# Other engines and another order at the end of the second attention, one register load per expert tile, row pairs

## What was changed

The loops stop at sequence 31, and what follows the last unit is written out as a tail of its own on every engine, with the steps of batches 6 and 7 (SIX, SEVEN) in another order. In the tail VectorE takes from GpSimd the low parts of heads and rows, gain and residual of batch 7 (row by row, as ScalarE delivers the rows one by one), the selection, the multiplication and the running count. The rows of batches 6 and 7 are turned by TensorE into two banks and copied by ScalarE and VectorE; before, four DMA transposes did it. In the experts, the register with a tile's expert is loaded once per tile (in the middle of `rise` of the tile before); before, it was loaded ahead of `rise` and again ahead of `fall`. A tile's rows lie as consecutive pairs in a partition.

```diff
-    ROUTED = 14
+    LATE = BATCHES - 2
+    SIX, SEVEN = LATE, LATE + 1
@@ gpsimd
+        def tail():
+            number_rows(SIX)
+            for q in range(2, 2 * BATCH):
+                send(LATE - 1, q)
+            differ(SIX)
+            out_scale(SEVEN)
+            for q in range(2):
+                send(SIX, q)
+            x_scale(SEVEN)
+            for q in range(2, 2 * BATCH):
+                send(SIX, q)
+            number_rows(SEVEN)
+            for q in range(2 * BATCH):
+                if q == 6:
+                    differ(SEVEN)
+                send(SEVEN, q)
@@ tensor
+        def turn_rows(k):
+            u = k % 2
+            pe.wait_ge(pay_lo, k + 1)
+            pe.wait_ge(t_lo, UNITS)
+            pe.wait_ge(exped_l, UNITS)
+            for i in range(2):
+                for c in range(BATCH):
+                    last = pe.matmul(turned_rows[i][:, c], pay[:, u, 0, c, D * i:D * i + D], w.identh[:], start=True, stop=True)
+                last.then_inc(rows_turned, 1)
...
+        def tail():
+            mix_values(*unit(UNITS - 1))
+            project(B - 2)
+            turn_rows(SIX)
+            choose(SIX)
+            project(B - 1)
+            number(SIX)
+            turn_rows(SEVEN)
+            choose(SEVEN)
+            number(SEVEN)
@@ scalar
+        def rows_high(k):
+            act.wait_ge(rows_turned, 2 * (k - LATE) + 1)
+            act.wait_ge(gated, k - 1)
+            act.activation(rows_t[:, k % 2, :, 0], turned_rows[0], ACT.Copy).then_inc(rows_hi, 1)
@@ vector
+        def rows_low(k):
+            u = k % 2
+            dve.wait_ge(pay_hi, k + 1)
+            dve.tensor_tensor(pay[:, u, 0, :, D:2 * D], normed_x, pay[:, u, 0, :, 0:D], ALU.subtract).then_inc(pay_lo, 1)
...
+        def residuals(k):
+            def one(t):
+                i = t % BATCH
+                dve.wait_ge(scaled, k + i + 1)
+                dve.tensor_tensor(w.X[:, t], zn[:, i], w.X[:, t], ALU.add).then_inc(summed, 1)
+            dve.wait_ge(biased, k + 1)
+            for t in range(BATCH * k, BATCH * k + BATCH):
+                i = t % BATCH
+                dve.wait_ge(out_normed, k + i + 1)
+                dve.tensor_tensor(zn[:, i], zn[:, i], w.gain1[:], ALU.mult).then_inc(scaled, 1)
+                if i:
+                    one(t - 1)
+            one(BATCH * k + BATCH - 1)
...
+        def route(k):
+            turned_low(k)
+            if k == SIX:
+                statistics(B - 2)
+                aggregate(B - 2)
+            top_two(k)
+            which(k)
+            compare(k)
+            select(k)
+            if k == SIX:
+                statistics(B - 1)
+                aggregate(B - 1)
+            tallies(k)
+            find(k)
+            multiply(k)
+            places(k)
+            count_up(k)
+
+        def tail():
+            rows_low(SIX)
+            normalise(*unit(UNITS - 1))
+            heads_low(B - 1, 1)
+            route(SIX)
+            residuals(SEVEN)
+            statistics_x(SEVEN)
+            aggregate_x(SEVEN)
+            shares(SIX)
+            rows_low(SEVEN)
+            route(SEVEN)
@@ experts, sync
-            sp.dma_start(rows[:, n % RX], w.tokens[bass.ds(row, T), :].rearrange("(r p) c -> p r c", p=S)).then_inc(rows_in[n % RX], 16)
+            sp.dma_start(rows[:, n % RX], w.tokens[bass.ds(row, T), :].rearrange("(p r) c -> p r c", p=S)).then_inc(rows_in[n % RX], 16)
@@ experts, tensor
-        def rise(n, first):
+        def rise(n):
+            first = firsts[n]
...
             for dst, i in ((h1[n % 2], 0), (h2[n % 2], 1)):
+                if i == 1 and n + 1 < TILES:
+                    firsts[n + 1] = expert(n + 1)
...
-        def fall(n, first):
+        def fall(n):
+            first = firsts.pop(n)
...
             if n < TILES:
-                rise(n, expert(n))
+                rise(n)
             if n >= LAG:
-                fall(n - LAG, expert(n - LAG))
+                fall(n - LAG)
```

More of the change, by code:

```diff
@@ L1167, in attention1 @@
     (xchain, pchain, out_scaled, x_scaled, rows_in, gated, topped, indexed, compared, diffed, gexped, onced, inverted, selected, ranked,
-     rank_read, multiplied, placed, tallied, counted_up, pay_hi, pay_lo, numbered, padded, counted) = (
+     rank_read, multiplied, placed, tallied, counted_up, pay_hi, pay_lo, numbered, padded, counted, rows_turned, rows_hi, rows_lo) = (
         m.sem(n) for n in ("xchain", "pchain", "out_scaled", "x_scaled", "rows_in", "gated", "topped", "indexed", "compared", "diffed",
                            "gexped", "onced", "inverted", "selected", "ranked", "rank_read", "multiplied", "placed", "tallied",
-                           "counted_up", "pay_hi", "pay_lo", "numbered", "padded", "counted"))
+                           "counted_up", "pay_hi", "pay_lo", "numbered", "padded", "counted", "rows_turned", "rows_hi", "rows_lo"))
     sent = w.sent
@@ L1181, in attention1 @@
     t_bank = bank[0][:, :].rearrange("p (h s) -> p h s", s=S)
+    turned_rows = [bank[i][:, :].rearrange("p (c s) -> p c s", s=S) for i in (0, 3)]
     score = [bank[1 + i][:, 0:2 * KV].rearrange("p (h k) -> p h k", k=KV) for i in range(2)]
@@ L1209, in sequences @@
     def sequences(body):
-        for b in range(B + ROUTED):
+        for b in range(B):
             body(b)
@@ L1269, in x_scale, with number_rows @@
             row_scale(1, w.mv[:, batch(k), 1], w.mv[:, batch(k), 0], EPS).then_inc(x_scaled, 1)
-        def fill(k):
+        def number_rows(k):
+            u = k % 2
+            if k >= 2:
+                pool.wait_ge(sent[u], 16 * 2 * BATCH * (k // 2))
+                pool.wait_ge(doubled[u], 16 * (k // 2))
+            pool.iota(pay[:, u].bitcast(INT32)[:, :, :, D:D + 1].rearrange("p i c o -> p i (c o)"),
+                      pattern=[[1, 2], [2 * S, BATCH]], base=2 * S * BATCH * k, channel_multiplier=2).then_inc(numbered, 1)
+        def rows_low(k):
             u = k % 2
             pool.wait_ge(pay_hi, k + 1)
-            pool.iota(pay[:, u].bitcast(INT32)[:, :, :, D:D + 1].rearrange("p i c o -> p i (c o)"),
-                      pattern=[[1, 2], [2 * S, BATCH]], base=2 * S * BATCH * k, channel_multiplier=2).then_inc(numbered, 1)
             pool.tensor_tensor(pay[:, u, 0, :, D:2 * D], normed_x, pay[:, u, 0, :, 0:D], ALU.subtract).then_inc(pay_lo, 1)
@@ L1341, in body @@
                 if k is not None and g == 2:
-                    fill(k)
+                    number_rows(k)
+                    rows_low(k)
                 k = ending(b, 9)
@@ L1362, in gpsimd @@
         sequences(body)
+        tail()
     def sync(sp):
@@ L1379, in rows, with double @@
                 sp.dma_start_transpose(rows_t[:, u, c], pay[:, u, 0, c, 0:2 * D]).then_inc(turned_x[u], 16)
+        def double(k):
+            u = k % 2
+            sp.wait_ge(pay_lo, k + 1)
             if k >= 2:
@@ L1384, in body @@
         def body(t):
[L1385 to L1389, removed]
+            if t >= 2:
+                sp.wait_ge(projected, t - 1)
+            for half in range(2):
+                heads(t, half)
             k = ending(t, 7)
-            if k is not None:
+            if k is not None and k < LATE:
                 rows(k)
+                double(k)
         sequences(body)
+        for k in (SIX, SEVEN):
+            double(k)
     def tensor(pe):
@@ L1466, in project @@
                 pe.wait_ge(rank_read, k + 1)
+            if t == B - 1:
+                pe.wait_ge(topped, 2 * SIX + 1)
             for i in range(H // 2):
@@ L1470, in project @@
             last.then_inc(projected, 1)
+        def turn_rows(k):
+            u = k % 2
+            pe.wait_ge(pay_lo, k + 1)
[5 more added lines that the diff above has]
+                last.then_inc(rows_turned, 1)
         def choose(k):
             u = k % 2
-            pe.wait_ge(turned_x[u], 16 * BATCH * (k // 2 + 1))
-            pe.wait_ge(out_copied, min(BATCH * k + 8, B))
+            if k < LATE:
+                pe.wait_ge(turned_x[u], 16 * BATCH * (k // 2 + 1))
+                pe.wait_ge(out_copied, BATCH * k + 8)
+            else:
+                pe.wait_ge(rows_hi, k - LATE + 1)
+                pe.wait_ge(rows_lo, k - LATE + 1)
+                pe.wait_ge(out_copied, B - 1 if k == SIX else B)
             if k:
@@ L1506, in body @@
                     scores(*unit(n + 1))
-                if 1 <= n <= UNITS:
+                if n:
                     mix_values(*unit(n - 1))
@@ L1510, in body @@
                     values(*unit(n + VALUES_AHEAD))
-                if 2 <= b < B + 2 and g == 1:
+                if 2 <= b and g == 1:
                     project(b - 2)
@@ L1580, in out_norm @@
                                       scale=rstd[:, 0, i:i + 1])
-            last.then_inc(out_normed, 1)
+                if k == SEVEN:
+                    last.then_inc(out_normed, 1)
+            if k < SEVEN:
+                last.then_inc(out_normed, 1)
         def normalise_x(k):
```

(65 more changed lines are left out.)

## What the kernel has to compute

```python
x = x + tanh(g_xattn[0]) * attention0(layernorm(x), ctx, ctx)
x = x + tanh(g_ffn[0]) * feed_forward0(layernorm(x))
x = x + tanh(g_xattn[1]) * attention1(ctx, layernorm(x), mask)   # 16 heads of 64, out @ Wout, then a layer norm
x = x + tanh(g_ffn[1]) * experts(layernorm(x))

def experts(x):                        # E = 8 experts, each row of x goes to 2
    gate = einsum('bsd,ed->bse', x, Wg)
    top_v, top_i = top_k(gate, 2)
    probs = softmax(top_v)
    for e in range(8):
        w_e = sum(probs * (top_i == e))
        h1, h2 = x @ W1[e].T, x @ W2[e].T
        out += (h1 * sigmoid(h1) * h2) @ W3[e].T * w_e
    return out
```

## Where the time went without the edit

| | |
|---|---|
| median of three runs | 1308.46 us |
| the profiled execution, its own time | 1310.83 us |
| its span | 1308.7 us |
| TensorE busy | 1035.4 us (79%) |
| VectorE busy | 878.0 us (67%) |
| ScalarE busy | 876.3 us (67%) |
| GpSimd busy | 879.7 us (67%) |
| mean granted clock of TensorE | 0.854 |

### Its profile

The page is one execution under the profiler, slowest core; times in us unless marked ns, Lnnn a source line. Parts: engine busy times, 40 slices in busy tenths (PEclk is TensorE's granted clock), DMA queues, the critical chain, the costliest instruction groups (busy, mean ns, idle before and its releaser), DMA issues.

```text
span 1308.7 us, 36650 instructions
## 1 busy us (share of the span) xinstructions
PE 1035.4 (79%) x13473; PEld 815.3 (62%) x13473; DVE 878.0 (67%) x2479; ACT 876.3 (67%) x1830; POOL 879.7 (67%) x994
## 2 busy tenths in 40 slices
PE   0569899994887459999999999999999981288860
PEld 0445677772544248888887878788787860266640
DVE  5789788885886966666675667767666741266645
ACT  0559899982664548888887878878887861166540
POOL 1170799993676737768778788788878886357661
PEclk9859555556998579999999999999999985599995
DMA  9995000000222001111211322131212211222216
GB/s 219 255 284 123 8 16 15 17 17 5 38 44 49 1 1 30 31 34 27 50 33 39 47 37 57 32 62 34 51 39 39 55 34 50 79 67 78 81 35 193
DMA packets 188834, 78.67 MB, mean 60 GB/s; under 512 B 118463, under 2 KB 184938, under 8 KB 188667
## 3 DMA queue, kind: packets, MB, share of 16 engines
q1 hardware_dynamic: 168859, 62.23, 22.1%
q0 software_dynamic: 4544, 8.67, 2.2%
q10 hardware_dynamic: 15264, 5.51, 1.7%
HBM read 19.54 MB, written 30.47 MB: 38 GB/s over the span
## 4 chain that ended last, share of the span: by engine, by line
PE 46%; POOL 7%; issue 4%; DVE 3%; another core or an unknown queue 2%; DMA 1%; ACT 1%; SPq 1%; POOLq 0%; ACTq 0%; DVEq 0%
PE bank L1399 11%; PE bank L1445 6%; PE bank L1893 4%; PE bank L1431 4%; PE bank L1427 4%; PE bank L1428 4%; PE bank L1429 4%; PE bank L1469 3%; PE bank L1416 3%; PE bank L1905 2%; POOL tokens L1317 2%; DVE X L1988 1%; POOL attention_pl_l L1223 1%; POOL attention_pl_c L1223 1%
## 5 line engine op out<-in xcount | busy, mean ns | idle before, releaser
L1661 DVE TENSOR_REDUCE attention_negmax<-bank 128x2 f16<-128x410 f32 x256 | 137.8, 580 | 152.6 <-PE bank L1416 152.1
L1223 POOL TENSOR_TENSOR attention_pl_l<-attention_probs_l,attention_ph_l 128x512 f16<-128x512 f32 x128 | 148.4, 1159 | 89.6 <-ACT attention_ph_l L1544 86.9
L636 POOL TENSOR_TENSOR attention_probs_l<-attention_probs,attention_probs_h 77x512 f16<-77x512 f32 x128 | 145.3, 1152 | 52.8 <-ACT attention_probs_h L718 48.6
L1223 POOL TENSOR_TENSOR attention_pl_c<-attention_probs_c,attention_ph_c 77x512 f16<-77x512 f32 x128 | 147.7, 1154 | 0.0
L2010 POOL DMA_INDIRECT outputs<-layer_kv x78 | 86.7, 1112 | 65.5 <-ACT layer_kv L1946 35.5
L1431 PEld LDWEIGHTS bank<-identh,attention_negmax 128*128 128x128 f16 (+1 forms) x1024 | 83.7, 107 | 56.3 <-issue 1.0
L1399 PE MATMUL bank<-layer_kv,ah 128*128 128x128 f16 x1024 | 108.4, 220 | 11.9 <-PEq L2123 11.8
L1445 PE MATMUL bank<-attention_vh_l,attention_ph_l 128*128 128x65 f16 x512 | 95.8, 195 | 17.9 <-POOL attention_pl_c L1223 17.9
L1399 PE MATMUL bank<-v1h,layer_kv 128*128 128x256 f16 (+1 forms) x512 | 105.8, 274 | 1.5 <-DVE attention_vl_c L1668 1.5
L1655 DVE SCALAR_TENSOR_TENSOR attention_tl<-bank,attention_th 128x512 f16<-128x512 f32 x128 | 87.8, 686 | 24.3 <-ACT attention_th L1535 24.3
L1544 ACT ACTIVATE attention_probs_l<-bank 128x512 f32<-128x512 f32 x128 | 76.2, 596 | 37.0 <-PE bank L1431 35.6
(11 more groups left out here) (370 smaller groups left out, 4089.0 us busy)
## 6 DMA issues: line engine op xcount, KB each, us to landing
tokens<-blank SPq DMA_DIRECT2D x1, 18360.0 KB, 71.0
layer_kv<-tokens SPq DMA_DIRECT2D x39, 136.0 KB
ctx<-outputs SPq DMA_DIRECT2D x8, 512.0 KB, 5.7
X<-in_x SPq DMA_DIRECT2D x4, 512.0 KB, 9.3
attention_pay<-attention_pay SPq DMA_DIRECT2D x8, 256.0 KB
out<-X ACTq DMA_DIRECT2D x8, 256.0 KB, 4.6
attention_turned_h<-attention_heads_h SPq DMA_TRANSPOSE x96, 2.2
attention_turned_l<-attention_heads_l SPq DMA_TRANSPOSE x96, 2.4
```

Of the source, the lines that this page charges most:

```text
L636: pool.tensor_tensor(probs_l[:, n % SLOTS], probs[:, n % 2], probs_h[:, n % SLOTS], ALU.subtract).then_inc(p_split, 1)
L1223: last = pool.tensor_tensor(low[:, g % 2], whole[:, g % 2], high[:, g % 2], ALU.subtract)
L1661: last = dve.tensor_reduce(negmax[:, g, 2 * i:2 * i + 2], score[i], AX.X, ALU.max, negate=True)
```

## Measured

New time over old: 0.9983, so close to no change.

The kernel after takes 1307.39 us (median of 20 runs, 1304.03 to 1310.5), the kernel before in the same session 1309.62 us: a ratio of 0.9983, with a 95% interval of 0.9976 to 0.9991. That is 0.17% or 2.2 us less, where 17 us less were forecast. The profiled execution took 1307.17 us, its span is 1305.4 us.

What follows compares the result with a forecast made beforehand. The prediction saw a chain of small dependent steps bounding the attention's end, and possibly the result scatter limiting the 39 expert tiles. 12 to 14 us plus 4 us gave 17 us less: likeliest 1291 us, range 1279 to 1299.

Steps and rivals of the forecast that it cites:

- the price of the expert tiles: Second stage, the 39 expert tiles: 4 us won, with half as many packets for the row loads included.
- The attention's end gets 12 to 14 us shorter: End of the second attention, up to the first expert tile's load: reordered tail steps save 12 to 14 us.
- the low parts: Attention's end, last batch: low parts on VectorE no longer wait for GpSimd's sends, some 2 us won.
- From the low parts to the products of the gates: Attention's end: TensorE turning and copies, about 2 us, replace 6.6 us with four DMA transposes; 4.5 us less.
- From the output scale to the row scale: Attention's end, last batch: bias, gain and residual row by row on VectorE, not two 1.26 us blocks; about 2 us.
- The last batch's output scale no longer waits for the gates of the batch before: Attention's end, ahead of the last row scale: this wait goes, about 4 us won.
- A faster TensorE gains 0.3 us per tile: Expert tiles: TensorE loses 27.3 us in 40 gaps before products whose register load goes; perhaps 0.3 us a tile.
- another core or an unknown queue: Expert tiles from 1235 us: ScalarE's 4.5 us waits for no engine, most likely the scatter of results.
- The strongest way to be slower: Expert tiles: 0.4 us stall in each of 39, scatter suffers; 16 us lost against 13 won, 1311 us; slower 0.03.
- Half as many packets for the row loads: Expert tiles' row loads: half the packets, counted within that stage's 4 us.

## Looking back

### Why the prediction was wrong

The kernel became faster, but by 2.2 us where 17 us were forecast (1291 us, range 1279 to 1299; measured 1307.39). The step that failed is the price of the expert tiles: 4 us won were forecast there, and 7.8 us were lost. The main cause is a regime that the expert tiles fell into: while GpSimd issues its indirect sends one behind the other, increments of TensorE's semaphores arrive 2.4 to 4.4 us after the instruction that makes them started, in place of 0.2 to 0.5 us, and ScalarE, VectorE and then TensorE itself wait for them. Three tiles take 11.1 us in place of 9.8. The kernel before was in that regime only for its last 12 tiles or so, the kernel after from the first. It cost 7.8 of the 11.3 us by which the first results came earlier. A pause behind every pair of sends, the only thing changed, brought 1299.5 us, and a shorter one 1295.1 us: that the loss goes when the rows of close sends are broken up is shown. Why the increments are late, and what sets the regime off, is not. The holds end as the last send of a row lands (1159.05 us, first landing 1159.07 us), which points at the sends' own traffic without showing a mechanism. The ends of products are modelled in the trace, so it does not tell a product that finished late from an increment that travelled late.

Point by point:

- *The attention's end gets 12 to 14 us shorter.* It got 10.0 us shorter (last block landed at 1122.2 us, before 1132.2). Its terms, between the starts of the steps that they name: the low parts start 5.2 us after the last row scale, before 8.5 us: 3.3 us won, where 2 were forecast. From the low parts to the products of the gates 2.6 us (1103.07 to 1105.68), before 7.7 us: 5.1 us, where 4.5 were forecast; turning on TensorE took 1.03 us and the copies 0.60 and 0.69 us, as ScalarE's copy of the same shape in the kernel before (0.59 us) had said. From the output scale to the row scale 6.8 us, before 8.9 us: 2.0 us, as forecast. From the products of the gates to the first send 5.2 us, before 4.6 us: 0.6 us lost, not forecast; the gates' increment arrived 1.0 us after its last product had started, beside a send. Added up with the 0.2 us of the next point these terms give the 10.0 us.
- *The last batch's output scale no longer waits for the gates of the batch before: about 4 us.* This step failed as well: it gave 0.2 us (1091.08 us, before 1091.31). In the new order TensorE's queue is turning, gates of batch 6, last projection, and all of it was ready early, but the gates' products, the last of which starts at 1082.2 us, count as done only at 1086.7 us. The last projection waits behind them until 1087.09 us. With pauses of 0.52 us between the pairs of sends at this place the increment came no earlier (1087.2 us). Both times it came as the last send landed, so the sends are not cleared, and the cause of this hold stays open.
- *A faster TensorE gains 0.3 us per tile, at most 4 us in all, since ScalarE waits up to 4.5 us for the scatter of results.* The wait was seen and its reason was wrong. In the regime a send has landed in full 2.3 us after its start, no later than in the faster steady part, and with the shorter pause the last results have landed 13 us sooner (1267.5 us against 1280.8); the scatter is no limit. The piece called "another core or an unknown queue" stood for a late increment of TensorE. The forecast took it for a limit that the tiles would run into again at the same rate; it was a regime in which they run at 3.70 us instead of 3.26.
- *The strongest way to be slower: the register load in the middle of the products stalls TensorE.* It does not: that load fell into running products, and the gaps shrank from 27.3 to 13.9 us. But the load alone, put into the kernel before, made it 0.66% slower (1317.8 us), by the regime.
- *Half as many packets for the row loads.* They are worth nothing that shows: the kernel with the new end alone and the one with the row pairs added have the same ratio to before, 1.0016.

What the parts are worth in these orders: the new end alone 1.0016, with the single load and the pairs 0.9983, the single load alone 1.0066, and all of it with the short pause 0.9900. The 10 us won in the attention's end are whole only in the last.

That a send's row on GpSimd ends before its data has moved is told in the Trainium skill, Perfetto Trace Analysis, section "DMA Instruction — SWDGE (GPSIMD)": the reported end is the end of descriptor generation. This trace agrees: a row lasts 0.98 us, and the last send of results and the last send to `tokens` have landed 2.04 and 2.31 us after their start. By that alone a queue of unfinished scatters was possible; the landing records exclude it: the last of six sends in a row, at 1156.99 us, has all its sixteen landings by 1159.25 us.

### What to carry to other kernels

A long wait for a release that the profile cannot name deserves a look at the semaphore records before it is called a bandwidth limit: here the waited increment was TensorE's own, its instruction started some 4 us before it arrived. Where GpSimd scatters beside a dense TensorE, look at the gaps between its sends; if they come in long rows with a common stall behind, try a short waited instruction between them, and judge every other change to that stage only after that. And a steady state in a trace may be one of two: before a term is priced "per tile", look whether the same kernel shows another rate somewhere else, as this one did in its last 12 tiles.

### What the runs showed of the hardware

- Increments of TensorE arrive 0.2 to 0.5 us after the start of their instruction in the steady part, and in one row of six indirect sends, 0.30 us apart, 2.4 to 4.4 us after it (those of turned rows up to 5.8 us in other rows). Increments of ScalarE in the same stretch were in time: its tanh ended at 1153.07 us and VectorE started 0.03 us later. In the hold itself, 1155.2 to 1159.0 us, neither engine had work, so nothing is shown of theirs there.
- The holds end about 2.1 us after the start of the last send of the row, when it lands: ten times within 0.1 us of its first landing in the kernel with the new end alone.
- One waited memset of 0.13 us between pairs of sends, 0.9 us from end to start, kept ScalarE's unnamed waits under 2 us and made the kernel some 11 us faster than without it (ratio to before 0.9900 in place of 0.9983).
- In several tiles of the kernel after the granted clock of TensorE fell to half (1.2 GHz) for 3.4 us, as at 1158.6 us, when TensorE had stood in a hold since 1156.3 us, and at 1172.3 us. The same holds with two register loads per tile brought no such fall between 1134 and 1263 us. With the pause of 1.0 us, and a TensorE busy 97% of 20 us, the clock stayed at full (2.4 GHz).
- The same instructions on the experts' tiles ran at 3.26 us per tile in one kernel and at 3.70 us in another whose only difference lay ahead of them.
